# Turning the normalised tiles by DMA transpose instead of on TensorE, with the first half of the pipeline five entries ahead

## Chip, cores, metric

The kernel runs on one NeuronCore of a Trainium2 chip. The metric is the device time of one execution in microseconds (us). In the profile PE is TensorE (matmuls), PEld its weight load, DVE is VectorE, ACT is ScalarE, POOL is GpSimd, SP is SyncE, which here only issues DMAs.

## What is computed

The input x has 64 entries of 128 x 512 numbers (float32). Two residual layers follow each other, both on relu(layernorm(x)):

```python
def _ada_gcn(xn, weight, bias):            # first layer; weight is the 128x128 matrix adj
    x_norm = xn / jnp.maximum(jnp.linalg.norm(xn, axis=-1, keepdims=True), 1e-12)
    mean_sim = jnp.einsum('nbl,mbl->nm', x_norm, x_norm) / B      # 512 x 512
    ...                                    # keep the 153 largest of each row: A
    An = dinv[:, None] * A * dinv[None, :]
    xw = jnp.einsum('nbl,lo->nbo', xn, weight)
    return jnp.einsum('sd,sbl->dbl', An, xw) + bias

def _L1_gnn_ref(h, causal_mask, W_lang, W_grav, W_V, W_O, gate_logit, log_sigma):
    z_l = h @ W_lang.T; z_g = h @ W_grav.T; v = h @ W_V.T
    ...                                    # A_l from cosines of z_l, A_g from distances of z_g
    K = w_l * K_l + (1.0 - w_l) * K_g      # rows made stochastic under the mask adj
    return (K @ v) @ W_O.T

h = relu(layernorm(x)); x = x + first(h, adj, bias)
h = relu(layernorm(x)); x = x + second(h, adj, W_lang, W_grav, W_V, W_O, ...)
```

The first layer needs one matrix An from all 64 entries before any entry can go on.

## The kernel before

Five programs, one for each engine, are written out by hand; semaphores order them. Products are made with float16 operands in two parts, a high part and a low part (the float32 value less its high part), as three matmuls (`split_product`, its lines L1270, L1271 and L1272 in every profile row of PE).

The first phase (to about 288 us) reads all entries, makes the similarity matrix, searches the threshold of the top 153 and builds An; the weights are prepared beside it. The second phase is the pipeline that the change touches. Entries go in groups of G = 4, and the program is the function `step2(g, parity, A, B_, C)`, with four slots j = 0 to 3, called for g = 0 to 16. In one step three groups are at work:

- The first half (A) takes entry b: `product_xw` (12 matmuls of 128 columns), evacuated to a high part (ACT) and a low part (DVE); `product_an` (12 matmuls of 512 columns, called AN here); `evacuate_y` on ACT (L712); `add_y` on DVE (residual add L1123, statistics L1126, L1129, L1132); a reciprocal root on POOL (L428); `mean_of_h1` on DVE (L1138); and `make_h1` on ACT (L719), which writes the normalised tile h1 as float32.
- Then h1 is turned. `transpose_h1` on PE (L1505) is four float32 transposes of 128 x 128 into the bank TB; `evacuate_tr` (ACT, L729) casts them into `h1t_hi`, and `low_tr` (DVE, L1143) writes the rest into `h1t_lo`. Both are double-buffered by group.
- The second half (B_) takes entry v = g*4 + j of the group before: the product V with W_V W_O (12 matmuls of 512 columns), `product_x` for both relations (called X0 and X1; 3(4-j) matmuls of 512 columns each, into one shared bank XB), evacuated by ACT (L725) and DVE (L1117), and `product_y` (Y0, Y1; 12 matmuls of 128 columns).
- The third part (C) makes the 128 x 128 kernels K of the group before that: turns of four tiles on PE (L1453), a long row of DVE instructions, and at the step's end four products OUT and the last residual add on DVE (L1235).

X0 of slot 0 contracts over all four entries of its group, so it needs all four turned. Where the bank XB is written again the matmul waits until DVE has read it (`xlo_ok`). In the kernel before, A works on b = (g+1)*4 + j: four entries ahead. SP stores and loads whole groups of four entries (1 MB each) between the ring of 16 tiles `xr` and HBM.

Of the kernel before, what the change touches and what calls it, by code (L numbers as in the profile page):

```python
# [41 lines left out]
GRAM_LAG = 3  # L42
RING = 16
# [16 lines left out]
def adj_layers(nc, x, adj, bias, w_lang, w_grav, w_v, w_o, gate_logit, log_sigma, out):  # L60
# [6 lines left out]
    with ExitStack() as ctx:  # L67
# [88 lines left out]
        h1 = [carve("two", N) for _ in range(2)]  # L156
        stats2 = carve("two", 6)
# [5 lines left out]
        spare = [raw[3][:, j, :].bitcast(F16) for j in range(2)]  # L163
# [59 lines left out]
        XW_FIRST = (WB, YB, TB, SB)  # L223
        Y_FIRST = (GG, XB, GG, XB)
# [5 lines left out]
        out_st = sem("out_st")  # L230
# [22 lines left out]
        x1_ok, st2_ok, ag2_ok, var2_ok, rstd2_ok, nmr2_ok, h1_ok, tr_mm, trhi_ok, trlo_ok = map(sem, ("x1_ok", "st2_ok", "ag2_ok", "var2_ok", "rstd2_ok", "nmr2_ok", "h1_ok", "tr_mm", "trhi_ok", "trlo_ok"))  # L253
# [35 lines left out]
        def _(sp):  # L289
# [37 lines left out]
            def store(g):  # L327
                slot = g % (RING // G)
                src = xr[:, slot * G * N:(slot + 1) * G * N] if isinstance(g, int) else xr[:, bass.ds(slot * (G * N), G * N)]
                dst = out_of_group[g] if isinstance(g, int) else out_of_group[bass.ds(g, 1)].rearrange("o l j n -> (o l) j n")  # L330
                sp.dma_start(dst, src.rearrange("p (j n) -> p j n", j=G)).then_inc(out_st, 16)

            for i in range(0, (NG - 4) // 2):
                for half in range(2):
                    g = i * 2 + half
                    sp.wait_ge(o_ok, g * G + G)
                    store(g)
                    sp.wait_ge(out_st, g * 16 + 16)
                    sp.wait_ge(x_in[half], i * 16 + (NG // 2 + 2) * 16)
                    load(g + 4, half)  # L340
            for g in range(NG - 4, NG - 1):
                sp.wait_ge(o_ok, g * G + G)
                store(g)
            for j in range(G):
                b = (NG - 1) * G + j
                sp.wait_ge(o_ok, b + 1)
                sp.dma_start(out[b], x_tile(b)).then_inc(out_st, 16)
            sp.wait_ge(out_st, (NG - 1 + G) * 16)
# [3 lines left out]
        def _(pool):  # L352
# [60 lines left out]
            h_low(3, 3)  # L413

# [15 lines left out]
            def step2(g, parity, A, B_, C):  # L430
                for j in range(G):
                    if C and j == 0:
                        pool.wait_ge(nrm_ok, g)
                        gp.tensor_tensor(rnorm, norm2, minus_half[:, 0:G], ALU.pow).then_inc(rnorm_ok, 1)
                    if A:
                        b = (g + 1) * G + j
                        if not (isinstance(g, int) and g == NG - 2 and j == G - 1):
                            h_low(b + 1, (j + 1) % G)
                        rstd_of_h1(b)


            for j in range(G):
                rstd_of_h1(j)
                if j == 0:
                    h_low(G, 0)
# [11 lines left out]
        def _(act):  # L457
# [82 lines left out]
            def make_h(b, j, load_parity, loaded):  # L540

                if j == 0:
                    act.wait_ge(x_in[load_parity], loaded)
# [25 lines left out]
            for j in range(2):  # L569
                make_h(j, j, 0, (NG // 2 + 1) * 16)  # L570
# [37 lines left out]
            def prepare(i):  # L608
# [22 lines left out]
                elif i == 24:  # L631
                    make_h(2, 2, 0, (NG // 2 + 1) * 16)
                elif i == 26:
                    make_h(3, 3, 0, (NG // 2 + 1) * 16)
# [19 lines left out]
            for i in range(HIGH_BITS, HIGH_BITS + LOW_BITS):  # L654
                count_signs(key_low, cand[1], i)
                prepare(i)
            high_parts(2, range(NC))
            low_parts(2, range(NC))

# [4 lines left out]
            def step2(g, parity, A, B_, C):  # L664
                for j in range(G):
# [8 lines left out]
                    b = (g + 1) * G + j  # L674
                    if A and j == G - 1:
                        evacuate_xw(b, j)
# [7 lines left out]
                    if A and j < G - 1:  # L684
                        evacuate_xw(b, j)
# [6 lines left out]
                    if C and j == 3:  # L692
                        act.wait_ge(kt_mm, g)
                        wait(act, o_mm, (g - 1) * G)
                        sc.copy(kt_hi, SB[:]).then_inc(kthi_ok, 1)
                    if A:
                        evacuate_y(b, j)
                        if not (isinstance(g, int) and g == NG - 2 and j == G - 1):
                            make_h(b + 1, (j + 1) % G, parity, (g + 2 - parity) * 8 + (NG // 2 + 1) * 16)
# [4 lines left out]
                    if A:  # L704
                        make_h1(b, j)
                if A:
                    evacuate_tr(b, parity, G - 1)

            def evacuate_y(b, j):
                act.wait_ge(y_mm, b + 1)  # L710
                wait(act, x1_ok, b - 1)
                sc.activation(y_out[j % 2], (Y_FIRST[b] if b < G else YB)[:], ACT.Identity, bias=bias_col[:, 0:1],  # L712
                              scale=undo[:, 3:4]).then_inc(y_ok, 1)
# [13 lines left out]
            def evacuate_tr(b, parity, j):  # L727
                act.wait_ge(tr_mm, b + 1)
                sc.copy(h1t_hi[1 - parity][:, :, j * P:(j + 1) * P], per_tile(TB[:])).then_inc(trhi_ok, 1)  # L729

            evacuate_y(0, 0)
            make_h(G, 0, 1, (NG // 2 + 1) * 16)
            evacuate_y(1, 1)
            make_h1(0, 0)
# [880 lines left out]
```

## Time and profile before

| | |
|---|---|
| median of 3 runs | 1093.27 us (1092.92 to 1093.52) |
| the profiled execution, own time | 1092.8 us |
| its span in the profile | 1091.0 us |
| PE busy | 986.5 us (90%) |
| DVE busy | 778.2 us (71%) |
| ACT busy | 601.4 us (55%) |
| POOL busy | 229.5 us (21%) |

Some 1.8 us lie around the span. Busy shares are averages over two phases with different limits: from 480 to 1000 us PE is busy for 518.3 of 520 us, in the first 330 us for 247.6.

### The profile page before, as it was taken

What the parts mean: (1) busy time and instruction counts of PE and PEld (TensorE: products, weight loads), DVE (VectorE), ACT (ScalarE), POOL (GpSimd) and SP (SyncE); (2) the same over time, 40 slices, a digit from 0 to 9 for tenths busy, and PEclk for the clock granted to TensorE, in tenths of its full rate; (3) what the DMA queues carried; (4) which work ended last, traced back from release to release, by engine and by line L of the source; (5) the groups of instructions that cost most, each with busy time, mean ns of one, the idle gap of its engine ahead of it and who ended that gap; (6) DMA issues with size and microseconds to landing.
All of it is one profiled execution on the core that took longest, in us unless ns stands there. A gap on an engine that the chain in (4) does not pass through costs nothing.

```text
span 1091.0 us, 19281 instructions
## 1 busy us (share of the span) xinstructions
PE 986.5 (90%) x7008; PEld 569.3 (52%) x7028; DVE 778.2 (71%) x1701; ACT 601.4 (55%) x1047; POOL 229.5 (21%) x239
## 2 busy tenths in 40 slices
PE   3799898536789999999999999999999999999994
PEld 1355455323445565555555555555555555555552
DVE  6888866999744576767677676767667676766756
ACT  6677675996345454555545455454545455554521
POOL 2455554002211111111111111211111121111100
PEclk9999999767689999999999999999999999999997
DMA  7323720000000002102020211202020120201002
GB/s 255 108 105 117 257 92 1 1 1 0 1 1 2 1 1 78 48 31 78 2 78 2 77 40 39 79 1 77 2 77 33 46 77 2 77 2 39 14 27 78
DMA packets 27905, 55.82 MB, mean 51 GB/s; under 512 B 1060, under 2 KB 1188, under 8 KB 27812
## 3 DMA queue, kind: packets, MB, share of 16 engines
q1 hardware_dynamic: 27812, 54.60, 14.4%
q8 instruction: 57, 0.93, 0.4%
q14 instruction: 36, 0.29, 0.1%
HBM read 37.81 MB, written 16.78 MB: 50 GB/s over the span
## 4 chain that ended last, share of the span: by engine, by line
PE 56%; issue 10%; POOL 2%; DVE 2%; ACT 2%; DVEq 0%; ACTq 0%; POOLq 0%
PE bank L1270 18%; PE bank L1271 17%; PE bank L1272 17%; PE bank L1505 2%; PE bank L1453 2%; POOL arena L404 1%; ACT arena L719 1%; POOL arena L428 1%; DVE xr L1235 0%; ACT arena L725 0%; DVE arena L1117 0%; DVE arena L1138 0%; ACT arena L546 0%; DVE arena L1180 0%; DVE arena L1213 0%
## 5 line engine op out<-in xcount | busy, mean ns | idle before, releaser
L1270 PE MATMUL bank<-arena 128*128 128x128 f16 (+2 forms) x832 | 194.9, 258 | 6.3 <-DVE arena L1117 3.5
L404 POOL TENSOR_TENSOR arena<-arena 128x512 f16<-128x512 f32 x64 | 79.1, 1237 | 569.6 <-ACT arena L546 496.0
L1271 PE MATMUL bank<-arena 128*128 128x128 f16 (+2 forms) x832 | 194.5, 258 | 0.0
L1272 PE MATMUL bank<-arena 128*128 128x128 f16 (+2 forms) x832 | 190.3, 257 | 0.0
L725 ACT ACTIVATE arena<-bank 128x512 f16<-128x512 f32 x128 | 76.2, 596 | 104.2 <-PE bank L1272 104.1
L1117 DVE SCALAR_TENSOR_TENSOR arena<-bank,arena 128x512 f16<-128x512 f32 x128 | 87.9, 687 | 61.4 <-ACT arena L725 61.2
L712 ACT ACTIVATE arena<-bank,bias_col,undo 128x512 f32<-128x512 f32 x64 | 49.7, 777 | 147.1 <-PE bank L1272 147.1
L1270 PEld LDWEIGHTS bank<-arena 128*128 128x128 f16 x832 | 81.7, 98 | 49.6 <-issue 10.6
L1271 PEld LDWEIGHTS bank<-arena 128*128 128x128 f16 x832 | 81.7, 98 | 35.6 <-issue 1.0
L1271 PE MATMUL bank<-wvo_lo,arena 128*128 128x512 f16 x256 | 97.8, 382 | 0.0
L1272 PE MATMUL bank<-wvo_hi,arena 128*128 128x512 f16 x256 | 97.7, 382 | 0.0
L1270 PE MATMUL bank<-wvo_hi,arena 128*128 128x512 f16 x256 | 97.6, 381 | 0.0
L1270 PE MATMUL bank<-an_hi,arena 128*128 128x512 f16 x248 | 94.7, 382 | 2.5 <-DVE an_lo L1093 2.4
L719 ACT ACTIVATE arena<-xr,arena 128x512 f32<-128x512 f32 x64 | 52.1, 814 | 78.9 <-DVE arena L1138 78.9
L1271 PE MATMUL bank<-an_lo,arena 128*128 128x512 f16 x248 | 94.5, 381 | 0.0
L1272 PE MATMUL bank<-an_hi,arena 128*128 128x512 f16 x248 | 94.5, 381 | 0.0
L1272 PEld LDWEIGHTS bank<-arena 128*128 128x128 f16 x832 | 81.8, 98 | 20.8 <-issue 1.3
L1123 DVE TENSOR_TENSOR xr<-xr,arena 128x512 f32<-128x512 f32 x64 | 44.1, 689 | 64.7 <-ACT arena L712 64.7
L384 POOL TENSOR_TENSOR arena<-arena 128x512 f16<-128x512 f32 x64 | 74.1, 1165 | 64.8 <-ACT arena L492 64.2
L1163 DVE SCALAR_TENSOR_TENSOR arena<-bank,arena 128x512 f16<-128x512 f32 x64 | 44.0, 687 | 57.6 <-ACT arena L682 57.6
L1270 PE MATMUL bank<-arena,tl_hi 128*128 128x512 f16 x160 | 61.6, 385 | 1.4 <-DVE arena L1143 1.4
L1271 PE MATMUL bank<-arena,tl_hi 128*128 128x512 f16 x160 | 61.7, 385 | 0.0
(256 smaller groups left out, 2225.7 us busy)
## 6 DMA issues: line engine op xcount, KB each, us to landing
xr<-in_x SPq DMA_DIRECT2D x31, 1024.0 KB, 5.4
out_x<-xr SPq DMA_DIRECT2D x15, 1024.0 KB, 4.3
xr<-in_x SPq DMA_DIRECT2D x2, 512.0 KB, 4.4
raw<-in_L_gnn_W_lang SPq DMA_DIRECT2D x1, 1024.0 KB, 7.8
raw<-in_L_gnn_W_grav SPq DMA_DIRECT2D x1, 1024.0 KB, 10.3
raw<-in_L_gnn_W_V SPq DMA_DIRECT2D x1, 1024.0 KB, 13.5
raw<-in_L_gnn_W_O SPq DMA_DIRECT2D x1, 1024.0 KB, 14.9
out_x<-xr SPq DMA_DIRECT2D x4, 256.0 KB, 2.1
```

The costliest lines, as they stand in the source:

```text
L384: gp.tensor_tensor(xn_lo[q % 4], xn[q % 4], xn_hi[q % 4], ALU.subtract).then_inc(xlo_done, 1)
L404: gp.tensor_tensor(h_lo[j % 2], hf[j % 2], h_hi[j % 2], ALU.subtract).then_inc(hlo_ok, 1)
L712: sc.activation(y_out[j % 2], (Y_FIRST[b] if b < G else YB)[:], ACT.Identity, bias=bias_col[:, 0:1], scale=undo[:, 3:4]).then_inc(y_ok, 1)
L719: sc.activation(h1[j % 2], x_tile(b), ACT.Relu, bias=nmr2, scale=rstd2).then_inc(h1_ok, 1)
L725: sc.activation(xt_hi[w], XB[:], ACT.Copy, scale=X_SCALE / (H_SCALE * W_SCALE)).then_inc(xhi_ok[w], 1)
L1117: ve.scalar_tensor_tensor(out=xt_lo[w], in0=XB[:], scalar=X_SCALE / (H_SCALE * W_SCALE), in1=xt_hi[w], op0=ALU.mult, op1=ALU.subtract).the ...
L1123: ve.tensor_tensor(x_tile(b), x_tile(b), y_out[j % 2], ALU.add).then_inc(x1_ok, 1)
L1163: ve.scalar_tensor_tensor(out=vp_lo[parity][:, j, :], in0=VB[:], scalar=X_SCALE / (H_SCALE * W_SCALE), in1=vp_hi[parity][:, j, :], op0=ALU ...
L1270: mm(out_, lh, rh, start=start, stop=False, **kw)
L1271: mm(out_, lh, rl_, start=False, stop=False, **kw)
L1272: return mm(out_, ll, rh, start=False, stop=stop, **kw)
L1453: last = nc.tensor.transpose(dst[:, j * P:(j + 1) * P], src[:, j, :], ident[:])
```

## The change

PE no longer turns h1. ACT casts h1 to a float16 high part `h1_hi`, DVE subtracts to `h1_lo`, both before turning, and SP issues two DMA transposes of 128 x 512 float16 from SBUF to SBUF for each entry. ACT makes h1 (and its high part) one slot later than before, ahead of `evacuate_y`; DVE makes the low part ahead of `add_y`. A now works on b = g*4 + j + 5. The prologue therefore has a fifth `product_xw` (in the first phase) and a fifth `product_an`, and the last slot of step 14 has no A. Stores and loads are of one entry (256 KB), four times as many, with one semaphore for each position in a group.

```diff
+FIRST = 5
...
+        h1_hi = [carve("two", N // 2, F16) for _ in range(2)]
+        h1_lo = [carve("two", N // 2, F16) for _ in range(2)]
...
-        XW_FIRST = (WB, YB, TB, SB)
-        Y_FIRST = (GG, XB, GG, XB)
+        XW_FIRST = (WB, YB, TB, SB, XB)
+        Y_FIRST = (GG, YB, GG, YB, GG)
...
# SP
+            def transpose_h1(b):
+                group, js = b // G, slice(b % G * P, (b % G + 1) * P)
+                wait(sp, turned[b % 2], 32 * (b // 2))
+                if group >= 2:
+                    sp.wait_ge(g_mm[1], (group - 1) * G)
+                sp.wait_ge(h1hi_ok, b + 1)
+                sp.dma_start_transpose(h1t_hi[group % 2][:, :, js], h1_hi[b % 2]).then_inc(turned[b % 2], 16)
+                sp.wait_ge(h1lo_ok, b + 1)
+                sp.dma_start_transpose(h1t_lo[group % 2][:, :, js], h1_lo[b % 2]).then_inc(turned[b % 2], 16)
...
+            for b in range(FIRST - 1):
+                transpose_h1(b)
+            for g in range(NG + 1):
+                for j in range(G):
+                    stored = (g - 2) * G + j
+                    if stored >= 0:
+                        store(stored)
+                    b = g * G + j + FIRST - 1
+                    if b < B:
+                        transpose_h1(b)
+                    if stored >= 0 and stored + RING < B:
+                        load_entry(stored + RING)
...
# ACT, in step2
+                    if b - 1 < B:
+                        make_h1(b - 1)
                     if A:
-                        evacuate_y(b, j)
...
-                    if A and j:
-                        evacuate_tr(b - 1, parity, j - 1)
-                    if A:
-                        make_h1(b, j)
...
-            def make_h1(b, j):
+            def make_h1(b):
                 act.wait_ge(nmr2_ok, b + 1)
-                wait(act, tr_mm, b - 1)
+                wait(act, h1lo_ok, b - 1)
                 settle(act)
-                sc.activation(h1[j % 2], x_tile(b), ACT.Relu, bias=nmr2, scale=rstd2).then_inc(h1_ok, 1)
+                sc.activation(h1[b % 2], x_tile(b), ACT.Relu, bias=nmr2, scale=rstd2).then_inc(h1_ok, 1)
+                act.wait_ge(h1_ok, b + 1)
+                wait(act, turned[b % 2], 32 * (b // 2))
+                sc.copy(h1_hi[b % 2], h1[b % 2]).then_inc(h1hi_ok, 1)
...
# DVE
+            def low_h1(b):
+                dve.wait_ge(h1hi_ok, b + 1)
+                wait(dve, turned[b % 2], 32 * (b // 2))
+                ve.tensor_tensor(h1_lo[b % 2], h1[b % 2], h1_hi[b % 2], ALU.subtract).then_inc(h1lo_ok, 1)
...
+                    if b - 1 < B:
+                        low_h1(b - 1)
                     if A:
-                        add_y(b, j)
+                        add_y(b, b % G)
...
# PE
-            def transpose_h1(b, j):
-                pe.wait_ge(h1_ok, b + 1)
-                wait(pe, trlo_ok, b)
-                for c in range(NC):
-                    last = nc.tensor.transpose(TB[:, c * P:(c + 1) * P], h1[j % 2][:, c * P:(c + 1) * P], ident[:])
-                last.then_inc(tr_mm, 1)
+            def wait_turned(b):
+                pe.wait_ge(turned[b % 2], 32 * (b // 2 + 1))
...
                         if j == 0:
-                            pe.wait_ge(trlo_ok, g * G + G)
+                            wait_turned(v + 2)
+                            wait_turned(v + 3)
```

The order on DVE in slot 2 of a step with all three parts; first before. The rows start with the last of C's row of instructions (L1211, L1213) and end with the first of the next slot; L1117 is the reading of XB.

```order
L1211 TENSOR_TENSOR arena<-arena 128x512
L1213 TENSOR_TENSOR arena<-arena 128x512 [waits mix]
L1123 TENSOR_TENSOR xr<-xr,arena 128x512 [waits y_ok]
L1126 BN_STATS arena<-xr 128x6 [waits x1_ok]
L1129 BN_AGGR arena<-arena 128x2 [waits st2_ok]
L1132 TENSOR_SCALAR arena<-arena 128x1 [waits rstd2_ok,ag2_ok]
L1117 SCALAR_TENSOR_TENSOR arena<-bank2,arena 128x512 [waits xghi_ok]
L1138 SCALAR_TENSOR_TENSOR arena<-arena 128x1 [waits h1_ok,rstd2_ok]
L1143 TENSOR_TENSOR arena<-bank6,arena 128x4x128 [waits trhi_ok]
```

Now, with the lines of the changed kernel (L1161 is the subtraction that makes the low part of h1, L1140 the residual add, L1134 the reading of XB):

```order
L1229 TENSOR_TENSOR arena<-arena 128x512
L1231 TENSOR_TENSOR arena<-arena 128x512 [waits mix]
L1161 TENSOR_TENSOR arena<-arena 128x512 [waits turned0,h1hi_ok]
L1140 TENSOR_TENSOR xr<-xr,arena 128x512 [waits y_ok]
L1143 BN_STATS arena<-xr 128x6 [waits x1_ok]
L1146 BN_AGGR arena<-arena 128x2 [waits st2_ok]
L1149 TENSOR_SCALAR arena<-arena 128x1 [waits rstd2_ok,ag2_ok]
L1134 SCALAR_TENSOR_TENSOR arena<-bank2,arena 128x512 [waits xghi_ok]
L1155 SCALAR_TENSOR_TENSOR arena<-arena 128x1 [waits h1_ok,rstd2_ok]
```

The low part's subtraction has moved from behind the reading of XB to ahead of the residual add, so one instruction more stands between C's row and the reading of XB.

The order on PE around the end of a step: before, from the last matmuls of Y1 (bank1) to the first of V (bank3) of the next step.

```order
L1271 MATMUL bank1<-arena 128x128
L1272 MATMUL bank1<-arena 128x128
L1505 MATMUL bank6<-ident,arena 128x128 [waits trlo_ok,h1_ok]
L1505 MATMUL bank6<-ident,arena 128x128 x3
L1270 MATMUL bank3<-wvo_hi,arena 128x512 [waits vlo_ok,o_ok,trlo_ok]
```

Now:

```order
L1279 MATMUL bank1<-arena 128x128
L1280 MATMUL bank1<-arena 128x128
L1278 MATMUL bank3<-wvo_hi,arena 128x512 [waits vlo_ok,o_ok,turned0]
```

The set of four transposes between the two is gone, and V waits for a DMA's semaphore (`turned0`) in place of `trlo_ok`; its wait for the bank (`o_ok`) stays.

SP's queue in the steady part of the second phase, before (L331 stores a group, L296 loads one):

```order
L331 DMA out_x<-xr 128x4x512 [waits o_ok]
L296 DMA xr<-in_x 128x4x512 [waits x_in0,out_st]
L331 DMA out_x<-xr 128x4x512 [waits o_ok]
L296 DMA xr<-in_x 128x4x512 [waits x_in1,out_st]
```

Now, two slots of it:

```order
L345 DMA out_x<-xr 128x512 [waits o_ok]
L339 DMA_TRANSPOSE arena<-arena 128x4x128 [waits h1hi_ok,gg_mm,turned0]
L341 DMA_TRANSPOSE arena<-arena 128x4x128 [waits h1lo_ok]
L349 DMA xr<-in_x 128x512 [waits st0]
L345 DMA out_x<-xr 128x512 [waits o_ok]
L339 DMA_TRANSPOSE arena<-arena 128x4x128 [waits h1hi_ok,gg_mm,turned1]
L341 DMA_TRANSPOSE arena<-arena 128x4x128 [waits h1lo_ok]
L349 DMA xr<-in_x 128x512 [waits st1]
```

Each slot now has a store, two transposes and a load in one queue; a step before had one store and one load.

## Rows read from the trace of the kernel before

**Rows 1.** The page, part 1: busy us, share of the span, instructions.

```profile
PE 986.5 (90%) x7008; PEld 569.3 (52%) x7028; DVE 778.2 (71%) x1701; ACT 601.4 (55%) x1047; POOL 229.5 (21%) x239
```

**Rows 2.** Windows, all engines: stretch, its length, busy times, granted clock, DMA share.

```profile
480.00:1000.00 520.00, 518.30 (x3718) 303.99 (x3717) 366.36 (x716) 270.52 (x433) 87.22 (x97) 1.00 0.12 44
```

**Rows 3.** The source view of L1505, and two rows of PE's timeline (start, duration).

```profile
L1505 PE MATMUL bank<-ident,arena x256: 272/273/333, 298.2 to 1031.7; 128*128 128x128 f32 x128
...
718.95 0.60 PE L1505 MATMUL bank<-ident,arena 128*128 128x128 f32 x4
719.39 0.38 PE L1270 MATMUL bank<-wvo_hi,arena 128*128 128x512 f16 x1
```

**Rows 4.** Timelines of DVE and PE, slot 2 and the start of slot 3.

```profile
728.87 0.69 DVE L1213 TENSOR_TENSOR arena<-arena 128x512 f32<-128x512 f32 x1
731.44 0.68 DVE L1117 SCALAR_TENSOR_TENSOR arena<-bank,arena 128x512 f16<-128x512 f32 x1
...
732.87 0.38 PE L1270 MATMUL bank<-arena,tl_hi 128*128 128x512 f16 x1
```

**Rows 5.** Timelines of PE, ACT, DVE and POOL, slot 3 to the next step's X0.

```profile
738.53 0.60 PE L1505 MATMUL bank<-ident,arena 128*128 128x128 f32 x4
742.55 0.66 PE L1505 MATMUL bank<-ident,arena 128*128 128x128 f32 x4 [0.15 <-ACT arena L719]
743.04 0.38 PE L1270 MATMUL bank<-wvo_hi,arena 128*128 128x512 f16 x1
746.30 0.38 PE L1270 MATMUL bank<-arena,tl_hi 128*128 128x512 f16 x1
...
734.83 0.59 ACT L695 CAST arena<-bank 128x512 f16<-128x512 f32 x1
738.93 0.62 ACT L550 CAST arena<-arena 128x512 f16<-128x512 f32 x1
741.68 0.82 ACT L719 ACTIVATE arena<-xr,arena 128x512 f32<-128x512 f32 x1 [1.16 <-DVE arena L1138]
...
741.38 0.16 DVE L1138 SCALAR_TENSOR_TENSOR arena<-arena 128x1 f32<-128x1 f32 x1 [0.51 <-POOL arena L428]
742.05 1.40 DVE L1235 SCALAR_TENSOR_TENSOR xr<-bank,undo,xr 128x512 f32<-128x512 f32 x2
...
740.80 0.55 POOL L428 TENSOR_TENSOR arena<-arena,minus_half 128x1 f32<-128x1 f32 x1
```

**Rows 6.** The end of step 0, PE's timeline.

```profile
353.90 0.22 PE L1270 MATMUL bank<-arena 128*128 128x128 f16 x1 [1.89 <-DVE arena L1117]
355.42 0.66 PE L1505 MATMUL bank<-ident,arena 128*128 128x128 f32 x4 [0.69 <-ACT arena L719]
355.92 0.43 PE L1270 MATMUL bank<-wvo_hi,arena 128*128 128x512 f16 x1
```

**Rows 7.** The pipeline's start: timelines of ACT, DVE and PE.

```profile
297.38 0.81 ACT L719 ACTIVATE arena<-xr,arena 128x512 f32<-128x512 f32 x1 [1.37 <-DVE arena L1138]
...
303.25 0.16 DVE L1138 SCALAR_TENSOR_TENSOR arena<-arena 128x1 f32<-128x1 f32 x1 [0.65 <-POOL arena L428]
306.62 0.16 DVE L1138 SCALAR_TENSOR_TENSOR arena<-arena 128x1 f32<-128x1 f32 x1 [0.66 <-POOL arena L428]
...
309.85 0.61 PE L1270 MATMUL bank<-arena,tl_hi 128*128 128x512 f16 x1 [1.40 <-DVE arena L1143]
```

**Rows 8.** DMA view: packets of a queue, and time from issue to landing.

```profile
q1 hardware_dynamic: 27812, 54.60, 14.4%
...
out_x<-xr SPq DMA_DIRECT2D x15, 1024.0 KB, 4.3
...
out_x<-xr SPq DMA_DIRECT2D x4, 256.0 KB, 2.1
```

**Rows 9.** SP's timeline: the stores of two groups.

```profile
697.78 0.38 SPq L331 DMA_DIRECT2D out_x<-xr  x1
745.96 0.38 SPq L331 DMA_DIRECT2D out_x<-xr  x1
```

More of the change, by code:

```diff
@@ L161, in adj_layers @@
         nmr2 = carve("two", 1)
-        spare = [raw[3][:, j, :].bitcast(F16) for j in range(2)]
+        spare = [raw[3][:, j, :].bitcast(F16) for j in range(FIRST - 2)]
         xw_first = [(xw_hi[0], xw_lo[0]), (xw_hi[1], xw_lo[1])] + [(r[:, 0:N], r[:, N:2 * N]) for r in spare]
@@ L229, in adj_layers @@
         small_in, w_in = sem("small_in"), sem("w_in")
-        out_st = sem("out_st")
+        ld = [sem(f"ld{j}") for j in range(G)]
+        st = [sem(f"st{j}") for j in range(G)]
         consts = sem("consts")
@@ L325, in _ @@
                 load(NG + g, g % 2)
[L327 to L340, printed above, removed]
@@ L344, in _ @@
             for j in range(G):
[L345 to L348, printed above, removed]
+                store((NG - 1) * G + j)
+            for j in range(G):
+                sp.wait_ge(st[j], NG * 16)
         @block.gpsimd
@@ L434, in step2 @@
                         gp.tensor_tensor(rnorm, norm2, minus_half[:, 0:G], ALU.pow).then_inc(rnorm_ok, 1)
-                    if A:
-                        b = (g + 1) * G + j
-                        if not (isinstance(g, int) and g == NG - 2 and j == G - 1):
-                            h_low(b + 1, (j + 1) % G)
+                    b = g * G + j + FIRST
+                    if b < B:
+                        if b + 1 < B:
+                            h_low(b + 1, (b + 1) % G)
                         rstd_of_h1(b)
[L442 to L445, printed above, removed]
+            for b in range(FIRST):
+                rstd_of_h1(b)
+                if b == 0:
+                    h_low(FIRST, FIRST % G)
             step2(0, 0, True, True, False)
@@ L568, in _ @@
             act.wait_ge(s_nmr, NS + 2)
-            for j in range(2):
-                make_h(j, j, 0, (NG // 2 + 1) * 16)
+            for b in range(2):
+                make_h(b)
             act.wait_ge(keys_ready, 1)
@@ L656, in _ @@
                 prepare(i)
+            make_h(4)
             high_parts(2, range(NC))
             low_parts(2, range(NC))
+            evacuate_first_xw(4)
             for c in range(NC):
@@ L1232, in step2 @@
                         dve.wait_ge(o_mm, c_b + 1)
-                        if A and j == 2:
-                            low_tr(b, parity, G - 1)
                         ve.scalar_tensor_tensor(out=x_tile(c_b), in0=OUT[j][:], scalar=undo[:, 2:3],
                                                 in1=x_tile(c_b), op0=ALU.mult, op1=ALU.add).then_inc(o_ok, 1)
-                if A and not C:
-                    low_tr(b, parity, G - 1)
             add_y(0, 0)
             mean_of_h1(0)
-            add_y(1, 1)
-            mean_of_h1(1)
-            low_tr(0, 1, 0)
-            add_y(2, 2)
-            mean_of_h1(2)
-            low_tr(1, 1, 1)
-            add_y(3, 3)
-            mean_of_h1(3)
-            low_tr(2, 1, 2)
-            low_tr(3, 1, 3)
+            for b in range(1, FIRST):
+                add_y(b, b % G)
+                mean_of_h1(b)
+                low_h1(b - 1)
             step2(0, 0, True, True, False)
@@ L1433, in _ @@
             pe.wait_ge(w_lo, 3 * NC)
+            product_xw(4, 0)
             for i in range(NC):
@@ L1522, in step2 @@
                         last.then_inc(v_mm, 1)
-                    if B_ and j == 0 and not C:
-                        transpose_h1(G - 2, G - 2)
                     if A:
@@ L1527, in step2 @@
                             pe.wait_ge(o_ok, g * G - 2 * G + 3)
-                        product_xw(b, j)
+                        product_xw(b, b % G)
                     if B_:
-                        if j == 0 and not C:
-                            transpose_h1(G - 1, G - 1)
                         if j == 0:
-                            pe.wait_ge(trlo_ok, g * G + G)
+                            wait_turned(v + 2)
+                            wait_turned(v + 3)
                         product_x(g, parity, j, 0)
@@ L1555, in step2 @@
                         product_x(g, parity, j, 1)
-                    if A and j:
-                        transpose_h1(b - 1, j - 1)
                     if C and j == 0:
```

97 lines of the change are left out of this document (46 added, 51 removed).

## The prediction

> **What bounds the kernel now.** I read the page's busy times first [rows 1]: PE 90%, DVE 71%, ACT 55%. That average hides two phases, so the windows come next: between 480 and 1000 us PE works for 518.3 of 520 us at granted clock 1.00, which is the full level of 2.4 GHz, while DVE is busy for 366.4 and ACT for 270.5 [rows 2]. In the second phase only PE's instructions set the time. A step of four slots takes 745.96 - 697.78 = 48.2 us [rows 9]. The source view of L1505 gives the transposes, 256 matmuls in 64 sets of four [rows 3]. The duration of one (273 ns) is not its price, since matmuls overlap; the price is from a set's start to the start of the next matmul, 719.39 - 718.95 = 0.44 us [rows 3]. If nothing else changed, the change would save 64 x 0.44 = 28.2 us. What follows asks how much of it other waits take back.
>
> **Steady steps, by slots.** I replay one step of before without the transposes. ACT and DVE do as much as before: a cast from PSUM becomes one from SBUF (0.62 us [rows 5], L550 has the same shape), a subtraction that read PSUM becomes one with two SBUF inputs (0.69 us, as L1213 [rows 4]). Only the places differ.
>
> Slots 0 and 1: DVE has room ahead of each point where PE waits. Each saves 0.44 us.
>
> Slot 2: DVE is late here. C's row of instructions ends with L1213, started at 728.87, and the reading of XB (L1117) follows at 731.44, done at 732.12; PE's next X0 wants XB at 732.87 [rows 4]. Slack 0.75. Now the new subtraction stands between them. Consecutive independent instructions there start 0.60 apart, so L1117 ends at 732.73, and with some 0.12 us of signalling X0 starts at 732.85, though without the transposes it could at 732.43. Saving 0.02 instead of 0.44: I price the new wait at 0.42 us a step.
>
> Slot 3 and the end of the step: two sets go (738.53 and 742.55), with a wait of 0.15 for h1. V began at 743.04; by PE alone it could begin at 738.53 + 2.59 (four OUTs) + 0.67 (Y1) = 741.79. But V writes a bank that DVE's first L1235 frees. Before, that one stood behind L1143 and started at 742.05 [rows 5]. L1143 is gone; what remains ahead is L1138, which waits for POOL (L428, started 740.80) and runs at 741.38 [rows 5]. So L1235 runs from about 741.54 to 742.24, and V starts at 742.35. Saving 0.69 us.
>
> A full step saves 0.44 + 0.44 + 0.02 + 0.69 = 1.59 us; steps 1 to 13 give 20.7.
>
> **The other steps.** Step 0 has no C. It loses two sets at 0.44. At its end PE stood at Y1 until 353.90, then for the transposes until V at 355.92 [rows 6]; Y1 takes 0.67, so V can come at 354.57: 1.35. The set before that wait was covered by it. Sum 2.2. Step 14 saves 0.9 in slots 0 to 2, and its slot 3 has no A: V and `product_xw` together last 746.30 - 743.04 = 3.26 [rows 5], and AN is as long as V, so AN and `product_xw` leave 3.3, their successors being paced by PE's remaining work and XB. Sum 4.2. The fifth `product_xw` runs in the first phase, where PE has idle time, and costs nothing; were that cover gone it would be 0.67.
>
> **The start.** Here the change costs. Step 0's first X0 started at 309.85 and waited for the fourth entry's low part [rows 7]. The chain on DVE and POOL takes 306.62 - 303.25 = 3.37 us for an entry [rows 7]. The new order on DVE puts the fifth entry's chain ahead of the fourth's subtraction: 306.62 + 3.37 = 310.0, the subtraction to 310.8, issue at 310.95, landing a DMA's time D later. Eight transposes also have to pass the queue. The first can start when the first h1 (297.38, done 298.2 [rows 7]) is cast, at 299.0. If they follow each other in full, the last lands at 299.0 + 8D. With D = 2.1, this is 315.8 (the chain alone would give 313.1), so X0 starts at about 315.9: 6.05 us later. The fifth AN fills part of the wait, which is why step 14 could be credited.
>
> **What a DMA transpose costs.** Before has none. Nearest below: a 256 KB store lands 2.1 us after its issue [rows 8]; 1 MB takes 4.3, so three quarters of a MB add 2.2 and the fixed part is about 1.4. A transpose moves 128 KB: at least 1.7 us. From above: the queue's 27812 packets took 14.4% of 16 engines' 1091 us [rows 8], 90 ns each for some 2 KB. If a transpose is cut into pieces of one block's row, 256 bytes, and each costs as much as such a packet, it is 512 x 90 / 16 = 2.9 us; in pieces of 128 bytes 5.8. I take D = 2.1, the smallest transfer that the trace shows.
>
> The Trainium skill, VectorE: DVE Perf Modes, The three transpose paths, speaks against the change: it gives 1309 ns for one 128 x 128 block by DMA and 390 ns by TensorE. Four blocks in a row would make 5.2 us, and by the sum below the time would be about 1122 us. Here TensorE's block costs 0.11 us in the flow [rows 3], and no row shows the DMA's.
>
> When does D show in steady state? The last entry of a group is turned latest. In slot 3, ACT is free of L695 at 735.4; h1 takes 0.82 and the cast 0.62 [rows 5], so the first transpose is issued at 736.9, the second 0.8 later. X0 of the next step needs both at 742.35 + 3.26 = 745.6. That leaves 8.7 us, or D = 4.35 if they are strictly serial. Beyond, each of 15 step ends pays 2D - 8.7. SP is no limit: a DMA's issue takes 0.38 us [rows 9], four of them in a slot of 12; a load waits for its store, issued before both transposes.
>
> **The sum.** 20.7 + 2.2 + 4.2 - 6.05 = 21.0 us less. The profiled execution took 1092.8 us (span 1091.0 and 1.8 around it), 0.5 below the median of 1093.27. I predict 1093.3 - 21.0, **1072 us**. As a function of D: 1069.8 + 8 max(0, D - 1.8) + 30 max(0, D - 4.35).
>
> **The rivals.**
>
> 1. *The transposes arrive late* (slower). Place: PE's wait for `turned` at X0 of slot 0. It decides from D = 4.4 us on, where the sum reaches the time before. At 5.8 us (pieces of 128 bytes): 1069.8 + 32.0 + 43.5 = 1145 us. For it: a transposing transfer may use pieces far smaller than the stores', whose packets are 2 KB. Against it: 128 KB is half of the smallest store. If DMA takes over 6 us, two exceed the 12 us of a slot, SP's queue sets the pace, and it is slower still. Chance 0.22.
>
> 2. *Late only a little.* D between 3.4 and 4.4, so the start grows and step ends stay covered: 1083 to 1093. Chance 0.08.
>
> 3. *The waits that I added are not there.* If XB and V's bank come free in time (slack is a few tenths in both places), steady steps save 4 x 0.44 + 0.15 = 1.9 or more; with the start at D under 1.8: 1072 - 2.4 - 13 x 0.3 = 1066, down to 1060 if the first PE clock drop is shorter too (PE's granted clock is low for some microseconds after the wait at 309.85, where a matmul lasts 0.61 instead of 0.38 [rows 7]). Chance 0.12.
>
> 4. *The order upsets something else*, such as `add_y` behind the subtraction in slot 0, where DVE is also busy, or POOL slowed by DVE's two SBUF inputs. A loss of 1 us a step brings it to 1087. Chance 0.05.
>
> The forecast has the rest, 0.53, and its own range is 1066 to 1083.
>
> **Range and chances.** A measurement of this kernel can tell about 0.2% (2.2 us) from no change. Low end 1061, where rival 3 ends; high end 1112, which is D = 4.9, inside rival 1. Above it lies 0.14, below it 0.02. Faster by over 0.2%: forecast, rivals 3 and 4, and most of 2: 0.75. Within 0.2%: 0.04, D at 4.35 to 4.45. Slower: 0.21.
>
> **What would show it.** In the changed kernel's profile: no 128 x 128 float32 matmuls but C's; DMA transposes landing 2 to 3 us after issue; in the waits of PE no line for `turned` beyond the first X0; a few tenths of idle before X0 of slot 3 behind the reading of XB, and before V of slot 0 behind the last residual add; a step of 46.6 us; the first X0 at 313 to 316 us. The forecast is wrong if a transpose takes over 4.4 us or if transposes and plain DMAs hold each other up; then PE's wait at X0 of slot 0 appears in each step, its granted clock may drop behind it, and the step grows over 48 us.

## The result, and the profile after

The changed kernel takes **1086.53 us** (median of 4 runs, 1085.67 to 1087.11), the kernel before beside it on the same chip 1093.1 (1092.73 to 1093.52). The ratio is 0.9939, with a 95% interval of 0.9926 to 0.9951: 0.6% faster. The forecast of 1072 had the sign. Its wide range (1061 to 1112, all rivals included) held the time, but the forecast's own range (1066 to 1083) did not: of the 21.0 us that it promised 6.6 came.

The page after, part 1, and the windows (columns as in [rows 1] and [rows 2]):

```profile
PE 958.2 (88%) x6752; PEld 538.9 (50%) x6772; DVE 794.9 (73%) x1701; ACT 606.3 (56%) x1047; POOL 235.0 (22%) x239
...
480.00:1000.00 520.00, 503.42 (x3569) 285.67 (x3567) 381.59 (x718) 275.70 (x435) 91.56 (x97) 1.00 0.26 66
```

The 256 matmuls are gone from PE (7008 to 6752 instructions), yet in the window in which PE used to work for 518.3 of 520 us [rows 2] it now works for 503.4. Work was taken away and idle time came in its place, at an unchanged granted clock of 1.00. Two views say where it is. First PE's waits, after (line, what it waited for, us in total, times, longest):

```profile
PE bank L1278 <- DVE arena L1134: 20.2, 19, 2.3
...
PE bank L1278 <- DMA arena<-arena: 7.0, 2, 6.8
...
PE bank L1278 <- issue: 4.5, 13, 0.4
```

The DMA transposes are waited for twice, both times at the start of step 0. What repeats is the reading of XB (L1134 now, L1117 before) and a small wait of 13 times without a named releaser. Next, slot 2 of a steady step, DVE's, POOL's and PE's timelines after (start, duration, last the idle time before it):

```profile
727.22 0.68 DVE L1161 TENSOR_TENSOR arena<-arena 128x512 f16<-128x512 f32 x1
727.82 1.65 DVE L1140 TENSOR_TENSOR xr<-xr,arena 128x512 f32<-128x512 f32 x1
729.61 0.69 DVE L1143 BATCH_NORM_STATS2 arena<-xr 128x6 f32<-128x512 f32 x1
...
730.73 0.68 DVE L1134 SCALAR_TENSOR_TENSOR arena<-bank,arena 128x512 f16<-128x512 f32 x1
...
727.40 1.51 POOL L422 TENSOR_TENSOR arena<-arena 128x512 f16<-128x512 f32 x1 [8.77 <-ACT arena L567]
...
731.47 0.39 PE L1278 MATMUL bank<-arena,tl_hi 128*128 128x512 f16 x1 [1.14 <-DVE arena L1134]
740.92 0.38 PE L1278 MATMUL bank<-wvo_hi,arena 128*128 128x512 f16 x1 [0.35 <-issue]
```

The residual add (L1140) takes 1.65 us where it takes 0.69 elsewhere. It is the only long row on DVE. POOL's subtraction that makes the low part of h (L422, 1.16 us when alone, 1.51 here) began at 727.40 and ended at 728.91, and the add ended 0.56 us behind it. Everything after it on DVE is 0.96 us late, and PE waits 1.14 us for XB. The source view of the add, before and after (duration min/median/max in ns):

```profile
L1123 DVE TENSOR_TENSOR xr<-xr,arena x64: 679/691/694, 293.5 to 1027.3; 128x512 f32<-128x512 f32 x64
```

```profile
L1140 DVE TENSOR_TENSOR xr<-xr,arena x64: 679/692/1647, 295.1 to 1015.1; 128x512 f32<-128x512 f32 x64
```

Its sum rose from 44.1 to 56.5 us, by 12.4: in slot 2 of each of steps 1 to 13 the add takes 1.64 or 1.65 us, 0.96 more, and nowhere else.

**The ledger.** V's first matmul of slot 0 marks a step. PE's timelines, before and then after, V of steps 0, 1, 14 and 15, and the last matmul of the kernel:

```profile
301.77 0.38 PE L1270 MATMUL bank<-wvo_hi,arena 128*128 128x512 f16 x1
...
983.95 0.38 PE L1270 MATMUL bank<-wvo_hi,arena 128*128 128x512 f16 x1
1031.76 0.38 PE L1270 MATMUL bank<-wvo_hi,arena 128*128 128x512 f16 x1
...
1087.33 0.38 PE L1272 MATMUL bank<-arena 128*128 128x512 f16 x1
```

```profile
304.89 0.39 PE L1278 MATMUL bank<-wvo_hi,arena 128*128 128x512 f16 x1 [0.25 <-DMA arena<-arena]
315.11 0.59 PE L1278 MATMUL bank<-arena,tl_hi 128*128 128x512 f16 x1 [6.79 <-DMA arena<-arena]
...
357.65 0.38 PE L1278 MATMUL bank<-wvo_hi,arena 128*128 128x512 f16 x1
...
980.33 0.38 PE L1278 MATMUL bank<-wvo_hi,arena 128*128 128x512 f16 x1 [0.35 <-issue]
1024.71 0.38 PE L1278 MATMUL bank<-wvo_hi,arena 128*128 128x512 f16 x1
...
1081.01 0.63 PE L1280 MATMUL bank<-arena 128*128 128x512 f16 x1
```

Step 1 began at 355.92 before [rows 6]. So, after minus before:

| stretch | predicted | measured |
|---|---|---|
| up to V of step 1 | -2.2 + 6.05 = +3.85 | 357.65 - 355.92 = +1.7 |
| steps 1 to 13 | -20.7 | 622.68 - 628.03 = -5.4 |
| step 14 | -4.2 | 44.38 - 47.81 = -3.4 |
| steps 15 and 16 | 0 | 56.30 - 55.57 = +0.7 |
| sum | -21.0 | -6.3 |

Of the 14.7 us missing, 15.3 are in steps 1 to 13; the other stretches together came out 0.6 better than forecast. Steps 2 to 13 last 47.90 us each, before 48.18; the forecast was 46.6. Step 1 is different: it took 49.86 us before and 47.89 after. The windows of step 1, before and after, show why (columns as in [rows 2]):

```profile
355.92:405.78 49.86, 49.71 (x346) 28.55 (x344) 32.31 (x64) 25.05 (x40) 8.08 (x9) 0.97 0.00 1
```

```profile
357.65:405.54 47.89, 46.40 (x332) 26.30 (x330) 33.04 (x64) 25.69 (x41) 8.45 (x9) 1.00 0.11 23
```

Before, PE stood still for only 0.15 us in step 1, as in step 2, but its granted clock was 0.97 where step 2 has 1.00. So some 1.7 of the 5.4 us gained in steps 1 to 13 are a clock that was lower before, in one step, and not transposes saved. Why it was lower there is not tested.

### The profile page after: what moved, and what is told of

Same layout as the page of the kernel before. It is cut to its first block, busy times and chain, and to the rows that moved or that the text cites. A ratio compares the mean times of both kernels' runs of the same rounds, so it can differ in the third digit from the quotient of the medians.

```text
span 1085.0 us, 19123 instructions
## 1 busy us (share of the span) xinstructions
PE 958.2 (88%) x6752; PEld 538.9 (50%) x6772; DVE 794.9 (73%) x1701; ACT 606.3 (56%) x1047; POOL 235.0 (22%) x239
## 3 DMA queue, kind: packets, MB, share of 16 engines
q1 hardware_dynamic: 98740, 71.39, 23.5%
## 4 chain that ended last, share of the span: by engine, by line
PE 55%; DVE 12%; issue 2%; ACT 1%; DMA 0%; DVEq 0%
PE bank L1278 18%; PE bank L1280 17%; PE bank L1279 17%; PE bank L1462 3%; DVE arena L1134 2%; DVE xr L1140 2%; ACT arena L748 1%; DVE arena L1143 1%; DVE arena L1228 1%; DVE arena L1216 1%; DVE arena L1161 1%; DVE arena L1229 1%; DVE arena L1213 1%; DVE xr L1251 0%; DVE arena L1224 0%
## 5 line engine op out<-in xcount | busy, mean ns | idle before, releaser
L422 POOL TENSOR_TENSOR arena<-arena 128x512 f16<-128x512 f32 x64 | 84.1, 1314 | 556.3 <-ACT arena L567 476.8
L1134 DVE SCALAR_TENSOR_TENSOR arena<-bank,arena 128x512 f16<-128x512 f32 x128 | 88.1, 688 | 76.7 <-ACT arena L748 75.2
L748 ACT ACTIVATE arena<-bank 128x512 f16<-128x512 f32 x128 | 76.3, 596 | 120.5 <-PE bank L1280 120.4
L706 ACT ACTIVATE arena<-bank 128x512 f16<-128x512 f32 x64 | 38.1, 596 | 109.4 <-PE bank L1280 109.4
L1278 PE MATMUL bank<-an_hi,arena 128*128 128x512 f16 x244 | 93.2, 382 | 2.9 <-DVE an_lo L1109 2.7
L1280 PE MATMUL bank<-an_hi,arena 128*128 128x512 f16 x244 | 93.0, 381 | 0.0
L402 POOL TENSOR_TENSOR arena<-arena 128x512 f16<-128x512 f32 x64 | 74.1, 1165 | 64.8 <-ACT arena L511 64.2
L1181 DVE SCALAR_TENSOR_TENSOR arena<-bank,arena 128x512 f16<-128x512 f32 x64 | 44.1, 689 | 57.0 <-ACT arena L706 56.7
L1140 DVE TENSOR_TENSOR xr<-xr,arena 128x512 f32<-128x512 f32 x64 | 56.5, 883 | 33.0 <-ACT arena L732 33.0
```

The source lines that it names most:

```text
L402: gp.tensor_tensor(xn_lo[q % 4], xn[q % 4], xn_hi[q % 4], ALU.subtract).then_inc(xlo_done, 1)
L422: gp.tensor_tensor(h_lo[j % 2], hf[j % 2], h_hi[j % 2], ALU.subtract).then_inc(hlo_ok, 1)
L706: sc.activation(vp_hi[parity][:, j, :], VB[:], ACT.Copy, scale=X_SCALE / (H_SCALE * W_SCALE)).then_inc(vhi_ok, 1)
L748: sc.activation(xt_hi[w], XB[:], ACT.Copy, scale=X_SCALE / (H_SCALE * W_SCALE)).then_inc(xhi_ok[w], 1)
L1134: ve.scalar_tensor_tensor(out=xt_lo[w], in0=XB[:], scalar=X_SCALE / (H_SCALE * W_SCALE), in1=xt_hi[w], op0=ALU.mult, op1=ALU.subtract).the ...
L1140: ve.tensor_tensor(x_tile(b), x_tile(b), y_out[j % 2], ALU.add).then_inc(x1_ok, 1)
```

## The experiments

Every ratio below is to the kernel before on the same chip. Two theories stood at the start. **P** (for port, a path into SBUF that DVE and POOL would share): the add with two inputs in SBUF comes behind POOL's start and is held until POOL is done. **D**: the rows of small DMA packets slow DVE or hold up the other transfers. With them, the sizes of the other terms.

**1. The subtraction behind the reading of XB in slot 2.** The diff is to the changed kernel:

```diff
-                    if b - 1 < B:
+                    late = C and j == 2
+                    if b - 1 < B and not late:
                         low_h1(b - 1)
                     if A:
                         add_y(b, b % G)
...
                         low_x(g, j, 1)
+                    if b - 1 < B and late:
+                        low_h1(b - 1)
```

> The changed kernel, with DVE's subtraction of h1's low part in slot 2 of a step with C put behind the reading of XB instead of ahead of the residual add. Theory P (port): in the changed kernel the residual add of that slot lasts 1.65 instead of 0.69 us because POOL's subtraction (two SBUF inputs) began before it; with the order restored the add lasts 0.69 in all 64 cases, PE no longer stands 1.14 us ahead of X0 of slot 3, and a step shrinks from 47.9 to about 46.6 us: 13 or 14 steps by 1.3 make 1086.5 - 17.5 = 1069 us (1068 to 1072). Theory O (order alone): only the 0.6 us by which the reading of XB was put back comes again, and the add stays long: 1086.5 - 14 x 0.6 = 1078 us.

1069.27 us (1068.26 to 1069.65), ratio 0.9781 [0.9768, 0.9794]. Moving one DVE instruction behind five others gives 17.3 us. A step lasts 46.56. PE's waits for the reading of XB at X0 fall to a single one of 0.25 us, and the source view of the add:

```profile
L1140 DVE TENSOR_TENSOR xr<-xr,arena x64: 679/688/694, 295.8 to 998.3; 128x512 f32<-128x512 f32 x64
```

The transposes by DMA are all there, so they are not what costs. But the run removes two things at once, 0.96 us of the add and 0.60 of an instruction ahead of XB.

**2. The order kept, POOL made to wait.** POOL starts its subtraction in slot 2 only when the add is done; DVE's order is that of the changed kernel.

```diff
+                        if C and j == 2:
+                            pool.wait_ge(x1_ok, b + 1)
                         if b + 1 < B:
                             h_low(b + 1, (b + 1) % G)
```

> The changed kernel, with one wait more: in slot 2 of a step with C, POOL's subtraction waits until DVE's residual add of that slot is done. The order on DVE is untouched. Theory P (port): the add falls back to 0.69 us, the reading of XB comes 0.96 earlier, POOL ends some 0.8 us later, so product_xw of slot 3 may wait a few tenths; net 0.6 to 0.9 us a step, 1074 to 1079 us. Theory D (the DMA transposes, issued at the same time, slow DVE's access to SBUF): the add stays at 1.65 us, nothing is gained, 1086 to 1090 us.

1074.87 us (1074.65 to 1075.74, 4 runs), ratio 0.9836 [0.9822, 0.9849]. DVE's and POOL's timelines of slot 2, then PE's first `product_xw` and X0 matmuls behind it:

```profile
721.70 0.68 DVE L1163 TENSOR_TENSOR arena<-arena 128x512 f16<-128x512 f32 x1
722.30 0.69 DVE L1142 TENSOR_TENSOR xr<-xr,arena 128x512 f32<-128x512 f32 x1
...
724.25 0.68 DVE L1136 SCALAR_TENSOR_TENSOR arena<-bank,arena 128x512 f16<-128x512 f32 x1
...
723.06 1.16 POOL L422 TENSOR_TENSOR arena<-arena 128x512 f16<-128x512 f32 x1 [9.95 <-DVE xr L1142]
...
724.32 0.22 PE L1280 MATMUL bank<-adj_hi,arena 128*128 128x128 f16 x1 [0.18 <-issue]
...
724.99 0.39 PE L1280 MATMUL bank<-arena,tl_hi 128*128 128x512 f16 x1
```

The same subtraction and add in the same order now take 0.68 and 0.69, and POOL, with neither beside it, 1.16. An added wait on POOL made the kernel 11.7 us faster, and a steady step 0.98 shorter (46.92). This separates the overlap with POOL from the place in DVE's order. POOL's later end (724.22) does hold up `product_xw`, but X0 behind it (724.99) starts 0.06 us after the reading of XB (L1136) ends, as it does in the changed kernel (731.41 and 731.47), so without POOL's wait it could not have started earlier. So 11.7 us are the overlap and the other 5.6 of run 1 the place: 0.36 in a steady step (46.92 against 46.56), where the forecast had 0.42, and the rest in step 14 and behind it. D can't explain a change that leaves every DMA as it was.

**3. The kernel before, with a reduction ahead of the add or behind it.** If P holds, it must also make the *old* kernel slow. The two runs add the same instruction, whose result nobody reads, one ahead of `add_y` (the first two added lines), the other behind it (the last two):

```diff
                     if A:
+                        if C and j == 2:
+                            ve.tensor_reduce(spare4, kg, X, ALU.add)
                         add_y(b, j)
+                        if C and j == 2:
+                            ve.tensor_reduce(spare4, kg, X, ALU.add)
```

> The kernel before, with one reduction of a tile of four kg's (128x512 to 128x4, one input in SBUF, about 0.69 us, result used by nobody) ahead of the residual add of slot 2 in the 13 steps that have it, so that this add comes behind POOL's start of h minus its rounded part instead of ahead of it. Theory P (an add with two SBUF inputs that comes after POOL has begun its subtraction waits until POOL is done): the add, 0.68 us now, takes 1.5 to 1.7; low_x behind it is late by 0.6 + 0.96 = 1.56, of which X0 of the next tiles absorbs 0.7 to 0.8, so 0.8 us a step are lost: 1103 to 1106. Rival (the order and the extra work alone, the add stays at 0.69): 0.6 us is absorbed, 1093 to 1094.

> The same reduction right behind the residual add of slot 2 instead: the same work on DVE, but the add still begins ahead of POOL. Theory P: the add stays at 0.69 us, X0 absorbs the 0.6 us, 1093 to 1095. Rival (the extra work on DVE is what costs): the same time as with the reduction ahead of the add, whatever that is.

Ahead: 1109.62 us (1109.48 to 1109.87, 4 runs), ratio 1.0151 [1.0137, 1.0165]. Behind: 1099.48 (1099.16 to 1099.9), 1.006 [1.0046, 1.0073]. DVE and POOL in slot 2 with the reduction ahead, then with it behind:

```profile
737.82 0.68 DVE L1220 TENSOR_REDUCE raw<-arena 128x4 f32<-128x512 f32 x1
738.41 1.29 DVE L1124 TENSOR_TENSOR xr<-xr,arena 128x512 f32<-128x512 f32 x1
...
738.00 1.16 POOL L405 TENSOR_TENSOR arena<-arena 128x512 f16<-128x512 f32 x1 [9.21 <-ACT arena L547]
```

```profile
731.35 0.69 DVE L1124 TENSOR_TENSOR xr<-xr,arena 128x512 f32<-128x512 f32 x1
...
733.30 0.68 DVE L1221 TENSOR_REDUCE raw<-arena 128x4 f32<-128x512 f32 x1
...
731.54 1.51 POOL L405 TENSOR_TENSOR arena<-arena 128x512 f16<-128x512 f32 x1 [9.21 <-ACT arena L547]
```

Who begins first decides. Ahead of the add, the reduction lets POOL begin first, and the add ends 0.54 us behind POOL's end (739.16), as in the changed kernel (0.56). Beside the reduction, with one input in SBUF, POOL keeps its 1.16, so the add takes 1.29 and not the 1.5 to 1.7 that was expected. With the reduction behind, the add is first, takes 0.69, and it is POOL that takes 1.51. The two runs differ by 10.1 us, 0.72 for each of the 14 steps that have the instruction (the text on record counted 13); 0.8 a step was expected. The absolute times miss: the reduction alone cost 6.4 us where 0 to 2 were expected. A steady step grows by 0.40 (48.58 against 48.18), all of it ahead of the AN product of slot 3, where PE's rows show 0.25 us of idle without a named releaser; why AN is late there was not tested.

**4. Stores and loads of a group.** The changed kernel with 1 MB stores and loads as before, and the kernel before with 256 KB ones.

```diff
-                    stored = (g - 2) * G + j
-                    if stored >= 0:
-                        store(stored)
+                    if g >= 2 and j == 0:
+                        store_group(g - 2)
```

> The changed kernel, with stores and loads of whole groups (1 MB) again, the rest as changed. If the size of stores and loads has no part in the result, 1086.5 within 1.5 us. Theory S (single entries cost something, by more issues in SP's queue between the transposes or by traffic at the wrong time): 1080 to 1084 us. If a whole group's load holds up transposes queued behind it, waits for the transposes appear on PE and it is slower than 1088 us.

> The kernel before, with stores and loads of one entry as in the changed kernel, nothing else. All theories of mine: hidden behind PE, 1093.1 within 1.5 us. Theory S: slower or faster by more than 2 us.

1087.77 us (1085.25 to 1088.57), ratio 0.995 [0.9938, 0.9963]; and 1093.15 (1092.57 to 1093.94), 1.0001 [0.9992, 1.001]. The size of the transfers does nothing that shows: in the changed kernel 1.2 us, inside the scatter of these runs, in the kernel before nothing.

**5. Each transpose twice.** The first goes to a tile that nobody reads.

```diff
+                sp.dma_start_transpose(spare_t[b % 2], h1_hi[b % 2]).then_inc(turned[b % 2], 16)
                 sp.dma_start_transpose(h1t_hi[group % 2][:, :, js], h1_hi[b % 2]).then_inc(turned[b % 2], 16)
```

> The changed kernel, with each DMA transpose issued twice: first into an unused buffer, then as before; all waits on them count both. Theory H (the transposes are hidden behind PE in the steady steps and cost only at the start): SP needs some 1.2 us to issue one, so at the start sixteen take 6 us more than eight and X0 of step 0 comes 6 us later; in the steady steps the last pair is then done 2.5 to 3 us later and still in time. 1086.5 + 6 = 1092.5 us (1091 to 1094). Theory L (they are just in time): PE waits for the transposes at X0 of slot 0 in each step, 1.5 us or more, 1110 us and above.

1097.69 us (1096.8 to 1099.73), ratio 1.0045 [1.0032, 1.0057]: 11.2 us more than the changed kernel, where some 6 were expected. SP's timeline at the start, and PE's waits for DMA in this run:

```profile
308.28 1.27 SPq L343 DMA_TRANSPOSE raw<-arena  x1
309.59 1.27 SPq L344 DMA_TRANSPOSE arena<-arena  x1
...
PE bank L1281 <- DMA arena<-arena: 13.1, 2, 10.6
```

Still two waits with that name, and a steady step is still 47.90 us. So in steady state the transposes are hidden with room for as many again; a step with 16 of them costs no more than one with 8. What grows is the start: the first X0 comes at 322.70, 7.6 us later, and V of step 1 8.7 us later. SP issues them back to back there, 1.3 us apart. Another 1.5 us come at the end, before X0 of step 15: PE stands still until 1037.60 without a named releaser, 2.6 us after the last transpose was issued (1035.01), which is the time that one takes to land. Step 14, with no A in its last slot, is shorter, and there the room is not enough for twice as many.

**6. Sixty idle sets of transposes on PE**, at the old places, in the kernel of run 1:

```diff
+            def idle_turn():
+                for c in range(NC):
+                    nc.tensor.transpose(TB[:, c * P:(c + 1) * P], mask[:], ident[:])
```

> As e1_sub_late, and PE again makes a set of four 128 x 128 float32 transposes at the four places of a step where the kernel before had them (60 sets; of a constant, into a bank that nobody reads; no wait). It prices what PE's share of the change is worth: 60 x 0.44 = 26.4 us, less what falls into PE's remaining waits (0.34 at each step's end): 1069.3 + 22 to 26 = 1091 to 1095 us. If PE were not the bound in the steady steps, less than 15 us.

1089.3 us (1087.81 to 1089.52), ratio 0.9961 [0.9948, 0.9973], 20.0 more than run 1. That is below the 22 to 26 expected. A step grows by 1.25 for four sets. Four times 0.44 is 1.76; PE's nameless wait before V is gone in this run (4.5 us in all in run 1, none here). The rows show it as 0.35, but its removal in run 7 shortens a step by 0.50, and that is the difference. So a set's price of 0.44 was right, where nothing else waits.

**7. Run 1, with the prologue and the end of a step put in order.** First `low_h1(3)` ahead of `add_y(4)` in the prologue alone:

```diff
+                if b == FIRST - 1:
+                    low_h1(b - 1)
                 add_y(b, b % G)
                 mean_of_h1(b)
-                low_h1(b - 1)
+                if b < FIRST - 1:
+                    low_h1(b - 1)
```

> As e1_sub_late, and in the prologue DVE makes the low part of the fourth entry ahead of the fifth entry's residual add. The second transpose of the fourth entry is then issued right behind the first (about 1.25 us behind it instead of 2.1), so the first X0 comes 0.8 us earlier: 1068.5 us. If the queue of eight transposes sets the start alone, nothing changes: 1069.3. If DVE's wait for the high part delays the fifth entry's chain: up to 1071.

1067.88 us (1067.12 to 1070.54), ratio 0.9772 [0.9759, 0.9786]; 1.4 less than run 1, within what such runs scatter. In the profiles the first X0 comes 1.1 us earlier (314.69, run 1 315.75), 0.8 were expected. Then also the first last-residual add of a step ahead of `mean_of_h1` in slot 3:

```diff
+                    if C and j == 3:
+                        last_add(g, 0)
                     if A:
                         mean_of_h1(b)
                 if C:
-                    for j in range(G):
+                    for j in range(1, G):
+                        last_add(g, j)
```

> As e6_late_start, and DVE's first last-residual add, which frees the bank that V writes, stands ahead of the short instruction that waits for POOL in slot 3. PE's 0.34 us before V of slot 0 go in 13 steps: 4.5 us less than e6, about 1064 us. If something else is as late there (the statistics of the same slot), 1 to 3 us less.

1062.28 us (1060.9 to 1063.28, 4 runs), ratio 0.9716 [0.9703, 0.973]. This is the best version: 31 us below the kernel before, 24 below the changed one. A step lasts 46.06, 0.50 less. The nameless wait is gone, and PE is busy again; its window:

```profile
480.00:1000.00 520.00, 519.36 (x3705) 296.30 (x3704) 383.35 (x751) 283.99 (x450) 93.71 (x100) 1.00 0.27 68
```

That also names the wait: `[0.35 <-issue]` before V was the bank that the first last-residual add frees, and it cost 0.50 a step; the prediction had 0.56 (742.35 less 741.79).

## Why the prediction was right in sign and wrong in size

**A set's price, 0.44 us: right** (run 6). **The number of sets, the first step that failed.** The part on steady steps says "Slots 0 and 1 ... Each saves 0.44 us" and then counts two more sets behind slot 3. A step has four sets, at the ends of slots 1, 2 and 3 and at its own end; slot 0 of a step with the old order turned nothing. So 1.59 should have been 1.15: 13 x 0.44 = 5.7 us that were never there. The check was in the text, whose rival 3 counts four sets. And run 7 confirms the count: 1.59 a step plus the two waits priced at 0.42 and 0.56 is 2.57, less the fifth set 2.13; in run 7, where neither wait is left, a step is 48.18 - 46.06 = 2.12 shorter than before.

**Slot 2, "I price the new wait at 0.42 us a step": the second step that failed, and the larger.** It counted the subtraction as one more instruction of 0.60 us. That part was right (0.36 by runs 1 and 2). It left out of the sum, without a reason, what the add, pushed behind POOL's start, would meet. PE lost 1.31 us a step there, 0.89 more than priced; 13 of them are 11.6 us. Run 2 gives 11.7 for the overlap alone. Together with the fifth set these are 17.3 us; that only 15.3 are missing in steps 1 to 13 is the clock of step 1 (1.7 us the other way), which the prediction did not have. Run 2 is the kernel that the prediction had in mind, with the place and without the overlap: its step saves 48.18 - 46.92 = 1.26 us, where 1.59 less the fifth set is 1.15. PE's loss is read from X0 of slot 3: 0.43 late where the two sets ahead of it had put V of the slot 0.88 early. In the kernel before the order of starts was the other way, as its timelines of DVE and POOL in slot 2 show:

```profile
729.48 0.68 DVE L1123 TENSOR_TENSOR xr<-xr,arena 128x512 f32<-128x512 f32 x1
...
729.67 1.51 POOL L404 TENSOR_TENSOR arena<-arena 128x512 f16<-128x512 f32 x1 [9.20 <-ACT arena L546]
739.68 1.16 POOL L404 TENSOR_TENSOR arena<-arena 128x512 f16<-128x512 f32 x1 [7.54 <-ACT arena L546]
```

The add led POOL by 0.19 us, and the 0.60 of the new instruction turned that round. Rival 4 named the mechanism in seven words ("POOL slowed by DVE's two SBUF inputs"), but with the victim exchanged and a chance of 0.05. Its time, 1087, is what was measured, by luck: its loss of 1 us a step was assumed and not worked out. What it names literally happens too, without a wait of PE behind it: in slot 0 POOL's subtraction took 1.16 us and began after the add's end, and now it begins 0.20 us behind the add's start (704.37 and 704.17) and takes 1.50.

The trace of before held the sign of it: POOL's subtraction takes 1.16 us in slot 3, where no DVE instruction with two inputs in SBUF runs beside it, and 1.51 in slot 2, where the add runs. The Trainium skill, SBUF — State Buffer, Who interferes with whom, says that a DVE instruction with two SBUF inputs contends with a GpSimd instruction that reads SBUF, that the lock on the shared ports is exclusive, and that issue order decides who blocks. The runs agree in who waits and until when: the add, which takes 0.69 us by itself, ends 0.54 to 0.56 us behind POOL's end in two kernels, so most of it runs only then. That a shared port is behind it is what the page states; the runs show who waits, and until when.

**End of the step, saving 0.69: right.** Set against before from V of slot 0 on, X0 of slot 3 comes 0.43 us later in its step and the next V 0.30 earlier, so 0.73 us were saved between them. The wait that the prediction foresaw there, behind the last-residual add, is the 0.35, and run 7 shows its place.

**The start, 6.05 us: near, but by luck.** X0 came 5.26 us later. The forecast took eight transposes in series, ending at 315.8; with the 2.5 us that one measured, the same sum would end at 319.0. They overlap, and so the queue was not the bound. SP's timeline after, the last two:

```profile
310.44 1.21 SPq L339 DMA_TRANSPOSE arena<-arena  x1
312.54 1.19 SPq L341 DMA_TRANSPOSE arena<-arena  x1
```

There is room between them: it is DVE's chain that set the time (it was to allow an issue at 310.95 and allowed 312.54), and then one landing. Run 7's first part, which shortens this chain, brings X0 forward by 1.1 us. The 1.6 us between 310.95 and 312.54 arose ahead of the chain: the first residual add starts at 295.1 where it started at 293.5 (the two source views above). The fifth `product_xw`, which the forecast put at nothing, is new in that stretch; what it alone costs was not tested. Step 0 gave back 3.5 from the first X0 on and not 2.2, so that V of step 1 was late by 1.7 rather than 3.85. The clock is again most of that difference: the 12 matmuls of the first X0 took 5.1 us before (309.85 to 314.95) and 3.9 after (315.11 to 319.00), where at the full level 12 such matmuls take 2.6; the granted clock from the first X0 to V of step 1 was 0.94 before and 0.97 after.

**D, taken at 2.1 us: 2.5 measured**, and hidden, as the bound of 4.35 said. Rivals 1 and 2, which held 0.30 of the chance, are refuted by this D, by PE's waits for DMA (two, both in step 0) and by run 5, although the measured time lies inside the 1083 to 1093 of rival 2. The pieces are far smaller than the stores', as rival 1 feared, but they are not as dear as the stores' packets, by which the prediction priced them at 90 ns. Run 5 moves 168372 packets where the changed kernel moves 98740, 544 for each added transpose, of about 241 bytes; by the rise of the queue's share of the 16 engines (23.5% to 31.3%) one takes some 20 ns, an estimate. "A DMA's issue takes 0.38 us" was wrong for a transpose: 1.2 us. It cost nothing in steady state, since SP has the room.

**Rival 3**, the waits not there, did not happen; run 7 brings it about by order, at 1062 where the rival had 1060 to 1066.

**Step 14 and the tail**: 3.4 for 4.2, and 0.7 lost where nothing was foreseen. From V of step 15 to the end the granted clock was 0.88 before and 0.86 after; neither was tested.

## What to carry to other kernels

When an instruction is inserted on DVE, look at what the instruction *behind* it will newly meet on POOL. If it reads two tiles from SBUF and POOL's instruction reads SBUF as well (here two tiles), the order of their starts decides who pays, and a shift of 0.60 us turned it round here, where the lead was 0.19. The remedy is to move one instruction (17.3 us here), or even to make POOL wait (11.7 us). A duration that is longer in one slot than in the others (1.51 against 1.16) is a mark of such a pair before anything is changed. And check a per-step saving against the count of what was removed: 256 matmuls are 64 sets, four a step.

## What was unexpected in the hardware

The issue view after (columns as in [rows 8]):

```profile
out_x<-xr SPq DMA_DIRECT2D x64, 256.0 KB, 3.1
xr<-in_x SPq DMA_DIRECT2D x48, 256.0 KB, 3.2
arena<-arena SPq DMA_TRANSPOSE x128, 2.5
```

A DMA transpose of 128 x 512 float16 from SBUF to SBUF lands 2.5 us after its issue and holds SP for 1.2 us, three times as long as a store's issue (0.38 [rows 9]); back to back they follow each other at 1.3 us, so they overlap in flight. The Trainium skill, VectorE: DVE Perf Modes, The three transpose paths, gives 1309 ns for one 128 x 128 block; four in a row would be 5.2 us, an estimate from that figure, and four in one transfer took less than half of it here. 256 KB stores take 3.1 us beside them, where the 64 of run 4's version of the kernel before took 2.0, without any effect on the time that shows.
